# Order of work in a fused attention and dense kernel: low dense weights behind VectorE's sums, turned rows ahead of copies, last dense weights one unit later

## Chip, cores, metric

One Trainium2 chip, one core of it. The metric is the device time of one execution in microseconds. Before the change the median of 3 runs is 407.13 us (407.02 to 407.24).

## What is computed

`x` is 8 batches of 128 rows by 512 columns, `ctx` has the same shape. Everything is float32; four blocks are added to `x` one after the other:

```
x += group_attention(layernorm(x), ctx)   # p = Wp.xn, g = Wg.c; att = sum(p*g) per group; z = att * (Wz.Wt.c);
                                          # group norm of z, weight and shift; + ctx
x += layernorm(x) @ (weight_q * scale).T + bias          # first dense layer, 512 x 512
x += Wo . softmax(q k / sqrt(96)) v       # q from layernorm(x): 16 heads of 96; k, v: 4 heads, from ctx and layernorm(x)
x += fake_quant(quant8(x_rows) @ quant8(kernel) + quant16(bias))  # last dense layer, 512 x 512
```

## The kernel before, in words

All precise products split each operand into a high part (rounded to the matmul's type) and a low part (the rest), and sum three products: high by high, high by low, low by high (`products`, L104 to L106). ScalarE makes high parts by a copy, VectorE or GpSimd makes low parts by a subtraction. So each matrix that goes into TensorE passes two engines first.

The 8 batches are worked in two quads of 4. TensorE's program is one list written out by hand. Its backbone is 52 projection units (`project`, keys, values and queries; 12 matmuls each, of 512 or 384 columns) which write three PSUM banks in turn; ScalarE (`projected`, L690) and VectorE (`projected`, L1039) copy a unit out as high and low part into one of four slots, and SyncE spills the slot to DRAM; unit u + 4 needs the slot of unit u to have landed. Unit numbers: 0 to 6 context of quad 0, 7 to 13 context of quad 1, 14 to 20 keys and values of the latents of quad 0, 21 to 32 its queries, 33 to 39 keys and values of quad 1, 40 to 51 its queries. Between the units stand the other products: the group attention and its group norm (sums of groups, L1467, and of deviations, L1472), turns of normalised rows (`turn`, transposes, L1479) and the first dense layer (`ffn`, L1491 to L1493).

The chain of quad 0 through the engines, which the change touches: VectorE `group_moments` (L976 to L986) -> TensorE `deviation_sums` (L1472) -> VectorE `group_variance` (L993, L996) -> GpSimd `group_root` (L487, L489) -> VectorE `first_sum` (L1015, the sum of the residual and the scaled z; two SBUF inputs) -> `x1_statistics` (L885, L893, L897, L898; the last two have two SBUF inputs) -> GpSimd `ln_root` (L479, L481) -> ScalarE `normalise` (L669) -> TensorE `turn` (L1479) -> ScalarE `turned_high` (L688) -> VectorE `turned_low` (L1037) -> TensorE `ffn` (L1491). Beside it GpSimd multiplies the first dense weights by their scales (`dense_scaled`, L516, four pieces), ScalarE makes their high parts (`dense_high`, L650) and GpSimd their low parts (`dense_low`, L523). `ffn(0)` waits for each low piece in turn.

The last dense layer's weights are quantised during the projections: VectorE maxima (L1062) -> TensorE turn of the maxima (`kernel_maxima_rows`, L1535) -> VectorE `kernel_scales` (L1069 to L1077) -> ScalarE `kernel_diagonals` (L713, eight activations) -> TensorE `kernel_spread` (L1543) -> VectorE scaling, rounding, integers -> `kernel_done`.

Every engine runs its own list in order; semaphores join them. In both kernels the context is loaded ahead of the constants.

Of the kernel before, what the change touches and what calls it, by code (L numbers as in the profile page):

```python
# [122 lines left out]
def build(nc, x, ctx, ctx_quads, consts, ffn_w, ffn_scales, ffn_bias, w_q, w_kv, w_o,  # L123
# [75 lines left out]
    with ExitStack() as stack:  # L199
        psum = stack.enter_context(nc.psum_tensor("psum", [P, 8, D], F32))  # L200

        def sem(name):
            return stack.enter_context(nc.semaphore(name))

        def sems(names):
            return [sem(n) for n in names.split()]

        key_first, const_in, ffn_in, fbias_in, kernel_in, bias_in = sems(
            "key_first const_in ffn_in fbias_in kernel_in bias_in")
        o_in = [sem(f"o_in{u}") for u in range(O_UNITS)]  # L210
        x_in, c_in = ([sem(f"{n}{i}") for i in range(B // 2)] for n in ("x_in", "c_in"))
# [5 lines left out]
        wzt_mm, wzt_out, ffn_scaled, ffn_high, ffn_low = sems("wzt_mm wzt_out ffn_scaled ffn_high ffn_low")  # L217
        ln0_mv, ln0_rstd, ln0_done, sum_done = sems("ln0_mv ln0_rstd ln0_done sum_done")
        p_mm, p_out, g_mm, weighed, z_mm, z_out, z_seen = sems("p_mm p_out g_mm weighed z_mm z_out z_seen")
# [34 lines left out]
        def chunk(tile, u, unit=UNIT):  # L254
            return tile[:, u * unit:(u + 1) * unit]
# [27 lines left out]
        with nc.Block() as block:  # L283

            @block.sync
            def _(sp):
# [91 lines left out]
                def output_weights(first, last):  # L378
                    for u in range(first, last):
                        sp.dma_start(chunk(o_raw, u), chunk(w_o, u)).then_inc(o_in[u], 16)  # L380

# [86 lines left out]
            def _(pool):  # L468
# [14 lines left out]
                def group_root(i):  # L483

                    at = columns(quad(i))
                    pool.wait_ge(gvar_ready, i + 1)
                    s.done(nc.gpsimd.tensor_tensor(gn_t[:, at], var_eps[:, at], minus_half[:], ALU.pow))  # L487
                    s.settle()
                    nc.gpsimd.tensor_tensor(gn_s[:, at], gn_t[:, at], att_w[:, at], ALU.mult).then_inc(gn_root, 1)  # L489
# [22 lines left out]
                def dense_scaled():  # L512

                    pool.wait_ge(ffn_in, 32)
                    for k in range(KC):
                        nc.gpsimd.tensor_tensor(ffn_sb[:, k], ffn_sb[:, k], scales_sb[:, k], ALU.mult)\  # L516
                            .then_inc(ffn_scaled, 1)

                def dense_low(first, last):

                    for k in range(first, last):
                        pool.wait_ge(ffn_high, k + 1)
                        nc.gpsimd.tensor_tensor(ffn_lo[:, k], ffn_sb[:, k], ffn_hi[:, k].bitcast(F32),  # L523
                                                ALU.subtract).then_inc(ffn_low, 1)
# [45 lines left out]
                sums(0, 4)  # L570
                dense_scaled()
                group_root(0)
                dense_low(0, 3)
                ln_root(0, ln1_mv, ln1_rstd)
                dense_low(3, 4)
                ln_root(1, ln1_mv, ln1_rstd)
# [41 lines left out]
            def _(act):  # L618
# [26 lines left out]

                def dense_high():

                    for k in range(KC):
                        act.wait_ge(ffn_scaled, k + 1)
                        nc.scalar.copy(ffn_hi[:, k], ffn_sb[:, k]).then_inc(ffn_high, 1)  # L650
# [71 lines left out]
                def output_high(first, last):  # L722

                    for u in range(first, last):
                        act.wait_ge(o_in[u], 16)
                        nc.scalar.copy(chunk(o_w_hi, u), chunk(o_raw, u)).then_inc(o_split[HI], 1)  # L726
# [65 lines left out]
                nc.scalar.copy(ident16[:], ident)  # L792
                projected(4, 6)
                dense_high()
                projected(6, CTX_END[0])
                projected(CTX_END[0], CTX_END[0] + 1)
                normalise(0, ln1_rstd, ln1_done)
                projected(CTX_END[0] + 1, CTX_END[0] + 3)
                turned_high("x", 0, 2)
                normalise(1, ln1_rstd, ln1_done)  # L800
                projected(CTX_END[0] + 3, CTX_END[0] + 4)
# [28 lines left out]
                projected(CTX_END[1] + 5, KV_END[0])  # L830
                normalise(3, ln1_rstd, ln1_done)
                for b in range(4, B):
                    projected(KV_END[0] + b - 4, KV_END[0] + b - 3)
                    turned_high("x", b, b + 1)
                projected(KV_END[0] + 4, KV_END[0] + 5)
                normalise(2, lat_rstd, lat_done)
# [3 lines left out]
                for b in range(4, B):  # L840
                    projected(KV_END[0] + b + 3, KV_END[0] + b + 4)
                    turned_high("l", b, b + 1)
                projected(KV_END[0] + 11, Q_END[0] + 2)
                kernel_diagonals()
                projected(Q_END[0] + 2, Q_END[0] + 4)
                kernel_scale_copy()
                projected(Q_END[0] + 4, KV_END[1] + 2)
                for u in range(O_UNITS):
# [27 lines left out]
            def _(v):  # L876
# [28 lines left out]
                def x1_statistics(i):  # L905
                    moments(pair(i), lambda b: s.settle())
                    aggregate(pair(i), ln1_mv)
# [101 lines left out]
                def first_sum(i):  # L1009

                    v.wait_ge(sum_done, 2 * i + 2)
                    v.wait_ge(gn_root, i // 2 + 1)
                    for b in pair(i):
                        v.wait_ge(z_out, b + 1)
                        s.done(nc.vector.scalar_tensor_tensor(xs[:, b, :], z_of(b), gn_s[:, b:b + 1], xs[:, b, :],  # L1015
                                                              ALU.mult, ALU.add))

# [259 lines left out]
                projected(CTX_END[0], CTX_END[0] + 1)  # L1277
                first_sum(1)
                projected(CTX_END[0] + 1, CTX_END[0] + 2)
                x1_statistics(1)  # L1280
                turned_low("x", 0, 1)
                projected(CTX_END[0] + 2, CTX_END[0] + 3)
                turned_low("x", 1, 2)
                x_statistics(2)
# [53 lines left out]
                kernel_maxima(1)  # L1338
                projected(Q_END[0], Q_END[0] + 1)
                kernel_scales()  # L1340
                projected(Q_END[0] + 1, Q_END[0] + 2)
                bias_quantised()
                projected(Q_END[0] + 2, Q_END[0] + 4)
                kernel_scaled(0, 2)
                projected(Q_END[0] + 4, Q_END[0] + 5)
                kernel_scaled(2, 4)
                projected(Q_END[0] + 5, Q_END[0] + 6)
                kernel_rounded()
                projected(Q_END[0] + 6, KV_END[1])
                kernel_integers()  # L1350
# [55 lines left out]
            def _(pe):  # L1406
# [319 lines left out]
                for b in range(QUAD, B):  # L1726
                    project(KV_END[0] + b + 3, KV_END[0] + b + 4)
                    turn("l", b)
                project(KV_END[0] + 11, Q_END[0] + 1)
                kernel_maxima_rows()  # L1730
                project(Q_END[0] + 1, Q_END[0] + 4)
                kernel_spread()
                project(Q_END[0] + 4, N_PROJ - 5)
                head_scores(0)
# [83 lines left out]
```

## Time and profile before

| | before |
|---|---|
| median of 3 runs | 407.13 us |
| profiled execution | 407.92 us |
| its span in the profile | 406.1 us |
| TensorE busy | 389.7 us, 96% |
| VectorE busy | 273.3 us, 67% |
| ScalarE busy | 209.8 us, 52% |
| GpSimd busy | 178.3 us, 44% |
| DMA | 78.40 MB, mean 193 GB/s |

Times inside the profile are counted from the start of the span. A row of a timeline gives start, duration, engine, line, operation, tiles and, in brackets, the engine's idle time ahead of it with who ended it. The chain that ended last lies on TensorE for 74% and on VectorE for 14%.

### The profile page before, as it was taken

To read this page: it belongs to the slowest core of one execution; us is meant where nothing else is said; L and a number is where in the kernel's file an instruction comes from. 1 tells how busy PE (TensorE), PEld (TensorE's weight loads), DVE (VectorE), ACT (ScalarE), POOL (GpSimd) and SP (SyncE) were. 2 spreads that over 40 slices of the span, in tenths; PEclk is the share of its full clock that TensorE was granted. 3 is DMA by queue.
4 is the path that set the end of the run, shared out by engine and by line. 5 is a ranking of instruction groups with operands and counts; after the bars stand their busy time and mean duration, and the time that the engine had idled before them with its cause. 6 is when DMAs were issued, how large, how long until landed. Compare 5 with 4: busy or idle time off the path is not lost.

```text
span 406.1 us, 6386 instructions
## 1 busy us (share of the span) xinstructions
PE 389.7 (96%) x2148; PEld 325.8 (80%) x2148; DVE 273.3 (67%) x529; ACT 209.8 (52%) x516; POOL 178.3 (44%) x159
## 2 busy tenths in 40 slices
PE   7999899999999999999999999999999999999991
PEld 6778697789788878888888788878788888878890
DVE  3798969668454376423467477688587677868887
ACT  4773358744224324364487665565566465564330
POOL 0688667973300000084344334155546465365420
PEclk9999999999999999999999999999999999999997
DMA  7999824144455999799866764672927649321112
GB/s 260 393 388 408 324 79 174 61 128 159 128 155 159 287 401 328 234 336 329 270 229 159 190 163 110 170 175 96 238 77 198 172 137 248 105 49 39 27 60 77
DMA packets 45951, 78.40 MB, mean 193 GB/s; under 512 B 4704, under 2 KB 29280, under 8 KB 45024
## 3 DMA queue, kind: packets, MB, share of 16 engines
q1 hardware_dynamic: 45632, 77.48, 61.4%
q10 hardware_dynamic: 288, 0.52, 0.4%
q8 instruction: 17, 0.28, 0.3%
q14 instruction: 14, 0.11, 0.1%
HBM read 45.48 MB, written 29.36 MB: 184 GB/s over the span
## 4 chain that ended last, share of the span: by engine, by line
PE 74%; DVE 14%; DMA 5%; ACT 3%; SPq 2%; issue 2%; POOL 1%; DVEq 0%; ACTq 0%
PE psum L104 14%; PE psum L106 14%; PE psum L105 14%; PE psum L1578 6%; PE psum L1606 5%; PE psum L1608 4%; PE psum L1607 4%; DMA o_t<-o_t 3%; DVE xs L1015 2%; DMA cs<-in_ctx 2%; PE psum L1491 2%; PE psum L1493 2%; PE psum L1492 2%; PE psum L1440 2%; DVE stats L885 2%
## 5 line engine op out<-in xcount | busy, mean ns | idle before, releaser
L528 POOL TENSOR_TENSOR probs<-probs,small_all 128x1024 f32<-128x1024 f32 x32 | 60.6, 1895 | 82.0 <-DVE small_all L1127 82.0
L733 ACT ACTIVATE probs<-psum,small_all 128x256 f32<-128x256 f32 x128 | 59.3, 485 | 3.8 <-DVE small_all L1120 3.8
L742 ACT CAST p_t<-psum 128x512 fp32r<-128x512 f32 x64 | 34.5, 592 | 36.4 <-PE psum L1578 36.4
L1139 DVE TENSOR_TENSOR o_t<-psum,o_t 96x512 fp32r<-96x512 f32 x32 | 22.0, 686 | 43.9 <-ACT o_t L749 43.9
L1052 DVE SCALAR_TENSOR_TENSOR stage<-psum,stage 128x512 fp32r<-128x512 f32 x24 | 16.6, 692 | 41.3 <-ACT stage L702 41.3
L1132 DVE TENSOR_TENSOR p_t<-psum,p_t 128x512 fp32r<-128x512 f32 x64 | 40.8, 679 | 0.0
L1120 DVE TENSOR_REDUCE small_all<-psum 128x4 f32<-128x1024 f32 x32 | 38.8, 1212 | 2.2 <-PE psum L106 1.5
L104 PE MATMUL psum<-hid_hi,q_hi 128*128 128x512 f32 x96 | 38.2, 398 | 0.0
L106 PE MATMUL psum<-hid_hi,q_lo 128*128 128x512 f32 x96 | 37.5, 391 | 0.0
L104 PE MATMUL psum<-k_t,q_t 96*128 96x256 f32 x128 | 37.5, 293 | 0.0
L105 PE MATMUL psum<-hid_lo,q_hi 128*128 128x512 f32 x96 | 37.5, 390 | 0.0
L105 PE MATMUL psum<-k_t,q_t 96*128 96x256 f32 x128 | 36.2, 283 | 0.0
L106 PE MATMUL psum<-k_t,q_t 96*128 96x256 f32 x128 | 36.1, 282 | 0.0
L1606 PE MATMUL psum<-o_w_hi,o_t 128*128 128x512 f32 x84 | 35.5, 423 | 0.5 <-DMA o_t<-o_t 0.5
L702 ACT ACTIVATE stage<-psum 128x512 fp32r<-128x512 f32 x24 | 14.3, 597 | 40.5 <-PE psum L106 39.4
L749 ACT CAST o_t<-psum 96x512 fp32r<-96x512 f32 x32 | 18.6, 582 | 31.2 <-PE psum L106 31.2
L509 POOL TENSOR_TENSOR o_w_lo<-o_raw,o_w_hi 128x1024 fp32r<-128x1024 f32 x6 | 14.4, 2399 | 45.5 <-ACT o_w_hi L726 45.5
L1578 PE MATMUL psum<-consts_sb,probs 128*128 128x128 f32 x256 | 33.4, 273 | 0.7 <-POOL probs L528 0.7
L1608 PE MATMUL psum<-o_w_hi,o_t 128*128 128x512 f32 x84 | 33.1, 394 | 0.0
L1607 PE MATMUL psum<-o_w_lo,o_t 128*128 128x512 f32 x84 | 32.8, 391 | 0.0
L1578 PEld LDWEIGHTS psum<-consts_sb,probs 128*128 128x128 f32 x256 | 28.7, 140 | 1.6 <-POOL probs L528 1.1
L733 ACT ACTIVATION_READ_ACCUMULATOR probs<-psum,small_all 128x1 f32 x128 | 27.5, 215 | 0.0
(197 smaller groups left out, 1021.0 us busy)
## 6 DMA issues: line engine op xcount, KB each, us to landing
q_t<-q_scratch SPq DMA_DIRECT2D x32, 384.0 KB, 8.0
q_scratch<-stage SPq DMA_DIRECT2D x24, 384.0 KB, 6.2
v_scratch<-stage_v SPq DMA_DIRECT2D x16, 384.0 KB, 3.0
k_t<-k_scratch SPq DMA_DIRECT2D x8, 768.0 KB, 5.9
val<-v_scratch SPq DMA_DIRECT2D x8, 768.0 KB, 4.5
k_scratch<-stage SPq DMA_DIRECT2D x12, 384.0 KB, 3.3
q_raw<-in_w_q SPq DMA_DIRECT2D x6, 512.0 KB, 8.9
q_scratch<-stage SPq DMA_DIRECT2D x24, 128.0 KB, 6.7
```

The source lines that it names most:

```text
L104: nc.tensor.matmul(out, lh, rh, start=(i == 0), stop=False)
L105: nc.tensor.matmul(out, lh, rl, start=False, stop=False)
L106: last = nc.tensor.matmul(out, ll, rh, start=False, stop=(i == n - 1))
L528: nc.gpsimd.tensor_tensor(probs[j % 3][:], probs[j % 3][:], rinv[j % 2][:].unsqueeze(2).to_broadcast([P, G, 2 * P]), ALU.mult)\
L733: ins = nc.scalar.activation(probs[j % 3][:, h, :], scores(j)[:, h, :], ACT.Exp, bias=neg_max[j % 2][:, h:h + 1], accum_out=rsum[j % 2][:, ...
L742: nc.scalar.copy(p_t[j % 2][:, HI, c, :], bank(PT_BANK[c])).then_inc(pt_hi, 1)
L1120: nc.vector.tensor_reduce(neg_max[j % 2][:], scores(j), AX.X, ALU.max, negate=True)\
L1132: nc.vector.tensor_tensor(p_t[j % 2][:, LO, c, :], bank(PT_BANK[c]), p_t[j % 2][:, HI, c, :].bitcast(F32), ALU.subtract).then_inc(pt_lo, 1)
L1578: ins = nc.tensor.transpose(psum[:, PT_BANK[c], h * P:(h + 1) * P], probs[j % 3][:, h, c * P:(c + 1) * P], ident)
L1606: nc.tensor.matmul(bank(WO_BANK), oh, wh, start=first, stop=False)
L1607: nc.tensor.matmul(bank(WO_BANK), oh, wl, start=False, stop=False)
L1608: ins = nc.tensor.matmul(bank(WO_BANK), ol, wh, start=False, stop=last)
```

## The change

Five edits. (1) GpSimd: the low dense weights are made in three portions instead of two: piece 0 ahead of `group_root(0)`, piece 1 after VectorE's first two sums, pieces 2 and 3 after its fourth; ScalarE's `dense_high` takes a range and its pieces are placed between the copies of units 4, 5 and 6. (2) VectorE's sums count on a semaphore of their own, `summed`, and each statistics instruction waits for its own batch's sum. (3) Turned rows of quad 0 are copied and split ahead of the copy of unit 9, and the statistics of batches 2 and 3 ahead of the copy of unit 8. (4) In quad 1 ScalarE's `normalise(3)` moves behind the copy of unit 21 and the turned rows of batch 4. (5) The steps on the last dense weights (turn of the maxima, scales, bias, diagonals, spread, scaling) come one unit later. The output weights' six semaphores are given up; these loads count on the `w_in` semaphores, up to 48.

```diff
-        o_in = [sem(f"o_in{u}") for u in range(O_UNITS)]
-        ln0_mv, ln0_rstd, ln0_done, sum_done = sems("ln0_mv ln0_rstd ln0_done sum_done")
+        ln0_mv, ln0_rstd, ln0_done, sum_done, summed = sems("ln0_mv ln0_rstd ln0_done sum_done summed")
@@ SyncE
-                        sp.dma_start(chunk(o_raw, u), chunk(w_o, u)).then_inc(o_in[u], 16)
+                        sp.dma_start(chunk(o_raw, u), chunk(w_o, u)).then_inc(w_in[u], 16)
@@ GpSimd
                 dense_scaled()
+                dense_low(0, 1)
                 group_root(0)
-                dense_low(0, 3)
+                pool.wait_ge(summed, 2)
+                dense_low(1, 2)
                 ln_root(0, ln1_mv, ln1_rstd)
-                dense_low(3, 4)
+                pool.wait_ge(summed, QUAD)
+                dense_low(2, 4)
                 ln_root(1, ln1_mv, ln1_rstd)
@@ ScalarE
-                def dense_high():
+                def dense_high(first, last):
-                    for k in range(KC):
+                    for k in range(first, last):
                         act.wait_ge(ffn_scaled, k + 1)
                         nc.scalar.copy(ffn_hi[:, k], ffn_sb[:, k]).then_inc(ffn_high, 1)
-                        act.wait_ge(o_in[u], 16)
+                        act.wait_ge(w_in[u], 48)
...
-                projected(4, 6)
-                dense_high()
+                dense_high(0, 1)
+                projected(4, 5)
+                dense_high(1, 3)
+                projected(5, 6)
+                dense_high(3, 4)
                 projected(6, CTX_END[0])
                 projected(CTX_END[0], CTX_END[0] + 1)
                 normalise(0, ln1_rstd, ln1_done)
-                projected(CTX_END[0] + 1, CTX_END[0] + 3)
+                projected(CTX_END[0] + 1, CTX_END[0] + 2)
                 turned_high("x", 0, 2)
+                projected(CTX_END[0] + 2, CTX_END[0] + 3)
                 normalise(1, ln1_rstd, ln1_done)
...
-                normalise(3, ln1_rstd, ln1_done)
                 for b in range(4, B):
                     projected(KV_END[0] + b - 4, KV_END[0] + b - 3)
                     turned_high("x", b, b + 1)
+                    if b == 4:
+                        normalise(3, ln1_rstd, ln1_done)
...
-                projected(KV_END[0] + 11, Q_END[0] + 2)
+                projected(KV_END[0] + 11, Q_END[0] + 3)
                 kernel_diagonals()
-                projected(Q_END[0] + 2, Q_END[0] + 4)
+                projected(Q_END[0] + 3, Q_END[0] + 5)
                 kernel_scale_copy()
-                projected(Q_END[0] + 4, KV_END[1] + 2)
+                projected(Q_END[0] + 5, KV_END[1] + 2)
@@ VectorE
-                    moments(pair(i), lambda b: s.settle())
+                    moments(pair(i), lambda b: v.wait_ge(summed, b + 1))
...
-                        s.done(nc.vector.scalar_tensor_tensor(xs[:, b, :], z_of(b), gn_s[:, b:b + 1], xs[:, b, :],
-                                                              ALU.mult, ALU.add))
+                        nc.vector.scalar_tensor_tensor(xs[:, b, :], z_of(b), gn_s[:, b:b + 1], xs[:, b, :],
+                                                       ALU.mult, ALU.add).then_inc(summed, 1)
...
                 first_sum(1)
+                x1_statistics(1)
                 projected(CTX_END[0] + 1, CTX_END[0] + 2)
-                x1_statistics(1)
-                turned_low("x", 0, 1)
+                turned_low("x", 0, 2)
                 projected(CTX_END[0] + 2, CTX_END[0] + 3)
-                turned_low("x", 1, 2)
...
-                projected(Q_END[0], Q_END[0] + 1)
+                projected(Q_END[0], Q_END[0] + 2)
                 kernel_scales()
-                projected(Q_END[0] + 1, Q_END[0] + 2)
+                projected(Q_END[0] + 2, Q_END[0] + 3)
                 bias_quantised()
-                projected(Q_END[0] + 2, Q_END[0] + 4)
+                projected(Q_END[0] + 3, Q_END[0] + 5)
                 kernel_scaled(0, 2)
-                projected(Q_END[0] + 4, Q_END[0] + 5)
+                projected(Q_END[0] + 5, Q_END[0] + 6)
                 kernel_scaled(2, 4)
-                projected(Q_END[0] + 5, Q_END[0] + 6)
+                projected(Q_END[0] + 6, KV_END[1])
                 kernel_rounded()
-                projected(Q_END[0] + 6, KV_END[1])
                 kernel_integers()
@@ TensorE
-                project(KV_END[0] + 11, Q_END[0] + 1)
+                project(KV_END[0] + 11, Q_END[0] + 2)
                 kernel_maxima_rows()
-                project(Q_END[0] + 1, Q_END[0] + 4)
+                project(Q_END[0] + 2, Q_END[0] + 5)
                 kernel_spread()
-                project(Q_END[0] + 4, N_PROJ - 5)
+                project(Q_END[0] + 5, N_PROJ - 5)
```

## Rows read from the trace of the kernel before

**Rows 1.** The page, part 1: busy us, share of the span, instructions

```profile
PE 389.7 (96%) x2148; PEld 325.8 (80%) x2148; DVE 273.3 (67%) x529; ACT 209.8 (52%) x516; POOL 178.3 (44%) x159
```

**Rows 2.** Waits of TensorE: who waits for whom, us in total, times, longest

```profile
PE psum L1491 <- DVE ln_t L1037: 1.4, 2, 0.9
...
PE psum L1479 <- ACT t L669: 0.9, 1, 0.9
...
PE psum L1535 <- DVE k_max L1062: 0.6, 1, 0.6
```

**Rows 3.** Timeline, VectorE and GpSimd, 32 to 36 us

```profile
32.16 2.27 POOL L516 TENSOR_TENSOR ffn_sb<-ffn_sb,scales_sb 128x512 f32<-128x512 f32 x1
33.92 0.53 DVE L979 SCALAR_TENSOR_TENSOR small_all<-mv,small_all 128x4 f32<-128x4 f32 x1
34.40 1.28 POOL L516 TENSOR_TENSOR ffn_sb<-ffn_sb,scales_sb 128x512 f32<-128x512 f32 x1
34.48 1.22 DVE L981 SCALAR_TENSOR_TENSOR small_all<-small_all 128x4 f32<-128x4 f32 x1
35.73 0.16 DVE L983 SCALAR_TENSOR_TENSOR small_all<-small_all,mv 128x4 f32<-128x4 f32 x1
```

**Rows 4.** Timeline, TensorE and GpSimd, 35.9 to 37 us

```profile
35.95 0.38 PE L1472 MATMUL psum<-small_all,consts_sb 128*128 128x4 f32 x2
36.91 1.02 POOL L487 TENSOR_TENSOR small_all<-small_all 128x4 f32<-128x4 f32 x1 [1.24 <-DVE small_all L996]
```

**Rows 5.** Timeline, VectorE: the sums of quad 0, one of quad 1

```profile
38.32 1.69 DVE L1015 SCALAR_TENSOR_TENSOR xs<-z_sb,small_all,xs 128x512 f32<-128x512 f32 x1 [0.94 <-POOL small_all L489]
39.93 1.77 DVE L1015 SCALAR_TENSOR_TENSOR xs<-z_sb,small_all,xs 128x512 f32<-128x512 f32 x1
43.42 0.16 DVE L898 SCALAR_TENSOR_TENSOR small_all<-mv,k_ones 128x2 f32<-128x2 f32 x1
44.42 0.75 DVE L1015 SCALAR_TENSOR_TENSOR xs<-z_sb,small_all,xs 128x512 f32<-128x512 f32 x1
91.61 0.74 DVE L1015 SCALAR_TENSOR_TENSOR xs<-t,small_all,xs 128x512 f32<-128x512 f32 x1
```

**Rows 6.** Timeline, TensorE, ScalarE and VectorE, 44 to 50 us

```profile
44.26 0.39 PE L106 MATMUL psum<-hid_hi,kv_lo 128*128 128x512 f32 x1
44.66 0.81 ACT L669 ACTIVATE t<-xs,small_all 128x512 f32<-128x512 f32 x1 [4.83 <-POOL small_all L481]
45.53 1.36 PE L1479 MATMUL psum<-consts_sb,t 128*128 128x128 f32 x8 [0.89 <-ACT t L669]
48.64 0.34 PE L106 MATMUL psum<-kv_hi,hid_lo 128*128 128x384 f32 x1
49.11 0.68 DVE L1037 TENSOR_TENSOR ln_t<-psum,ln_t 128x512 fp32r<-128x512 f32 x1
49.85 0.50 PE L1491 MATMUL psum<-ffn_hi,ln_t 128*128 128x512 f32 x1 [0.87 <-DVE ln_t L1037]
```

**Rows 7.** Timeline, ScalarE and TensorE, 99 to 104 us

```profile
99.96 1.52 ACT L669 ACTIVATE t<-xs,small_all 128x512 f32<-128x512 f32 x2 [1.27 <-POOL small_all L481]
102.39 0.39 PE L106 MATMUL psum<-hid_hi,q_lo 128*128 128x512 f32 x1
103.34 0.50 PE L1491 MATMUL psum<-ffn_hi,ln_t 128*128 128x512 f32 x1 [0.56 <-DVE ln_t L1037]
```

**Rows 8.** Timeline, TensorE and ScalarE, 148 to 157 us; last, busy time by stretch

```profile
148.41 0.66 PE L1535 MATMUL psum<-consts_sb,k_max 128*128 128x128 f32 x4 [0.56 <-DVE k_max L1062]
152.44 0.59 ACT L704 CAST stage<-psum 128x512 fp32r<-128x512 f32 x1 [3.32 <-DMA q_scratch<-stage]
152.92 2.46 ACT L713 ACTIVATE k_diag<-consts_sb,small_all 128x128 f32<-128x128 f32 x8
156.50 1.88 PE L1543 MATMUL psum<-k_diag,k_ones 128*128 128x512 f32 x4
143.00:153.00 10.00, 9.44 (x44) 7.54 (x43) 7.14 (x10) 1.78 (x5) 0.00 (x0) 1.00 1.06 401
```

## Prediction

> **What bounds the kernel now.** I read the page first. TensorE is busy for 96% of the span [rows 1], so a change of order can only win back the few gaps that TensorE has, and only if they don't reappear later. The second view is TensorE's waits: outside the first microseconds three of its waits are touched by this diff: 0.9 us for rows that ScalarE normalises, 1.4 us in two parts for turned rows that VectorE splits, and 0.6 us for the maxima of the last dense weights [rows 2]. The third view is the timeline around each gap. In it I count a gap from the start where the next matmul could have begun (last start plus the usual spacing, 0.23 us for 512 columns, 0.17 us for 384) to where it did begin, because the listed idle time begins at a modelled end.
>
> - First turn: the last product starts at 44.26, the turn at 45.53 [rows 6]: 45.53 - 44.49 = 1.04 us lost.
> - Quad 0, first dense product: 48.64 and 49.85 [rows 6]: 49.85 - 48.81 = 1.04 us.
> - Quad 1, first dense product: 102.39 and 103.34 [rows 7]: 103.34 - 102.62 = 0.72 us.
> - Turn of the weights' maxima at 148.41, idle 0.56 us [rows 8]; with the same 0.16 us between modelled end and possible start as in the gaps above, 0.72 us.
>
> Together 3.52 us: no version of these reorderings can gain much more.
>
> **Why the first two gaps are there.** VectorE and GpSimd stand in each other's way when VectorE reads two SBUF tensors. The tiny L979 and L981 (4 columns) last 0.53 and 1.22 us, and each ends where GpSimd's running multiply ends: 33.92 + 0.53 = 34.45 against 32.16 + 2.27 = 34.43, and 34.48 + 1.22 = 35.70 against 34.40 + 1.28 = 35.68. The next one, L983, lasts 0.16 us since GpSimd then has nothing to do [rows 3]. The same holds for the sums of `first_sum`: 1.69 and 1.77 us while the low dense weights run beside them, 0.74 us in quad 1 where nothing does [rows 5]. The rows thus say that a blocked instruction waits for the whole running instruction. The Trainium skill (SBUF — State Buffer, Who interferes with whom) says the same of a VectorE instruction with two SBUF inputs, and adds that issue order decides who blocks; by that rule the part of this change that starts a low weight early stalls VectorE and the whole sum is the forecast's 404.9 us; without it the sum would be rival (a)'s 403.7 us. Both are worked out below from rows alone.
>
> **Part 1, the low dense weights (GpSimd, L573 to L576).** Removed: the three low weights beside the sums. The two sums of batches 0 and 1 run from 38.32 to 39.93 + 1.77 = 41.70, 3.38 us; alone they take 0.66 + 0.75 = 1.41 us [rows 5] (0.66 is the spacing of two such sums; I take it a little under the 0.74 of one). Gain on VectorE: 1.97 us.
>
> Added: `dense_low(0, 1)` now stands right after the multiplies and ahead of `group_root(0)`, and its high part is ready, since ScalarE makes it as soon as the first multiply is through. So it starts at about 35.66 and holds until 35.70 + 1.25 = 36.95 (a subtract of this size alone is like the multiply of 1.28 [rows 3]). VectorE's L983 is issued at 35.73 [rows 3], has two SBUF inputs, and so ends at 36.97 in place of 35.89: 1.08 us late. Behind it in VectorE's queue are the rest of the group moments, the copy of unit 5 and the group variance, all of the quad's chain; who waits is TensorE, whose deviation product starts at 35.95 [rows 4], 0.06 us after L983: it has no slack, so 1.08 us is a new gap there. `group_root(0)`, at 36.91 now [rows 4], starts at 37.99. The bounds of this cost are 0 (GpSimd takes the port after L983) and 1.3 us (one whole subtract). I take 1.08, since L981 in the same spot is blocked in just that way.
>
> Net on the chain: first sum at 38.32 + 1.08 = 39.40, second ends 40.81 instead of 41.70, 0.89 us early. The per-batch wait `summed` lets the first statistics start before the second sum has drained; I take 0.1 us, bounds 0 and 0.15. `ln1_mv` then comes at about 42.55 instead of 43.42 + 0.16 = 43.58 [rows 5]. The one low weight released by `summed` = 2 runs 40.87 to 42.15, beside statistics with one input, and is over before the next two-input instruction at about 42.3. The normalised rows start at 44.66 now [rows 6], then at 43.63; the first is done 0.81 later, 44.44. TensorE, 1.08 us late, wants it at 44.49 + 1.07 = 45.56. So the first gap is gone, but its place is taken by the one at the deviation product: the turn is at 45.56 against 45.53, gain 0.
>
> **Part 2, turned rows ahead of copies.** TensorE reaches the first dense product at 48.81 + 0.03 = 48.84. Is VectorE's split ready? The second pair of sums starts 44.42 - 43.58 = 0.84 us after `ln1_mv` [rows 5], so at 43.39, and ends at 44.80. `summed` = 4 then releases two low weights, 44.86 to 47.4. The statistics follow at once; their L897 (two SBUF inputs) is issued at about 46.3 and is blocked until 47.42, L898 ends 47.50. Then one copy (0.60 spacing) and the split of batch 0 (0.68 [rows 6]): done at 48.78. That is 0.06 us ahead of need, which is no reserve, but the gap falls from 1.04 to about 0.1. The last low weight, at 47.4, is wanted after 49.5; ScalarE's turned copy of batch 0 is ready at about 47. The copy of unit 9 behind the turned rows is wanted only by unit 12, some 10 us later. Gain 0.95 us; bounds 0.6 (split 0.35 late) and 1.04. The ScalarE side costs nothing: the copy of unit 5 comes 1.1 us later than now behind two high weights, at 35.0, and VectorE wants it after 36.0; unit 6 is after the fourth high weight in both.
>
> **Part 3, quad 1.** `normalise(3)` takes 1.52 us at 99.96, and the copy of unit 21 and the turned rows stand behind it [rows 7], though both are ready from 99.9. Moved behind them, the split of batch 4 is done near 101.4, TensorE wants it at 102.62: the gap of 0.72 us goes whole. The two normalised batches come 0.55 us later and are wanted by turns some 6 us on. `first_sum(2)` and `(3)` have no GpSimd work beside them, so `summed` gives them 0.1 us that nobody waits for.
>
> **Part 4, last dense weights one unit later.** Unit 34 (2.74 us of products) now covers the wait for the maxima, which are ready at 148.37: gap of 0.72 us gone. But `kernel_scales` now stands behind the copy of unit 34 on VectorE. ScalarE makes that copy at 152.44, having waited 3.32 us for the spill of the same slot to land [rows 8], while the DMA engines are busy for the whole stretch [rows 8]. In the clock of before: copy done for VectorE at 153.06, scales 153.67 to 154.97, eight diagonals (2.46 [rows 8]) to 157.49. TensorE's spread, at 156.50 now [rows 8], follows three units of which one K unit has become a V unit (0.6 shorter), and 2.74 more ahead, less the gap: about 157.88. The slack shrinks from 1.1 to 0.4 us. `kernel_rounded` moves behind one copy; the scores want it 10 us and more later. Removing `o_in` costs and gives nothing: the same six transfers count on `w_in`.
>
> **The sum.** 0 + 0.95 + 0.72 + 0.72 = 2.39 us, less 0.15 for the small slacks at the split and the spread = 2.2 us. The profiled execution took 407.92 us with a span of 406.1, 0.8 us over the median of the runs, so the difference is carried over: 406.1 - 2.2 = 403.9 of span, 407.13 - 2.2 = 404.9 us. The later stages (softmax, output) wait for TensorE's own products, so they should shift whole.
>
> **Rivals.** (a) No collision at L983: GpSimd's early weight slips between. Then all four gaps go, 3.4 us, 403.7 us. Against it: L979 and L981. Chance 0.10. (b) Part is given back: the split for the first dense product is 0.3 or more late, the spread waits for its diagonals, or the moves of the attention output, behind loads of keys and queries, land no earlier. Gain 0.9 to 1.8, about 405.7 us. For it: slacks of 0.1 and 0.4 us. Chance 0.22. (c) The chain collides more than once, for instance also `L897` of the first pair against the second low weight (1.1 us), so that the first two gaps stay: gain 0 to 0.8, 406.7 us. Chance 0.10. (d) Slower: the landing that unit 34's copy waits for is set by the full DMA queue and not by TensorE, so it does not come earlier with it but later. TensorE stalls from 0.4 us of lateness on; from 2.2 + 0.4 = 2.6 us on the kernel is slower than before, and at 3.6 us it is at 408.1 us. Against it: the loads that fill the queue are themselves released by TensorE's products. Chance 0.05. The forecast keeps 0.53.
>
> **How the numbers follow.** A measurement here can tell about 0.2%, 0.8 us. Faster by more: the forecast, (a), (b) nearly whole: 0.84; within: (c) and a rest, 0.11; slower 0.05. Range for 8 in 10: from (a)'s side 403.7 to (b)'s far end at 406.2.
>
> **What would show it.** L983 at some 1.2 us and a wait of TensorE for VectorE at L1472 of about 1 us; the first four sums at 0.75 us; low weights at 1.3 us; second L897 near 1.1 us; no wait at L1479, at most 0.3 at L1491, none at L1535, none at L1543. If L983 takes 0.16 us, (a) holds; a wait at L1543 means (b) or (d).

## The result and the profile after

The changed kernel takes 405.71 us, median of 6 runs (404.79 to 406.61), against 407.21 us of the kernel before (6 runs, 407.02 to 407.62): ratio 0.996, 95% interval 0.9945 to 0.9976, 1.5 us faster. Measured twice more beside the kernel before it gave 404.78 against 407.35 us (ratio 0.9944, 0.993 to 0.9958) and 404.87 against 407.17 us (0.9945, 0.9933 to 0.9957), 2.3 to 2.6 us faster. The forecast was 2.2.

| | before | after |
|---|---|---|
| median, first measurement | 407.21 us | 405.71 us |
| profiled execution | 407.92 us | 404.79 us |
| its span | 406.1 us | 402.7 us |
| TensorE busy | 389.7 us (96%) | 389.0 us (97%) |
| VectorE busy | 273.3 us | 271.5 us |
| GpSimd busy | 178.3 us | 176.9 us |

The spans differ by 3.4 us, but the profile of before is of an execution slower than all of the runs above (407.92 us) and that of after is of the fastest of six. So the first thing to settle was what the two profiles may be compared in. Waits of TensorE, profile after (who waits for whom, us in total, times, longest), against [rows 2]:

```profile
PE psum L104 <- DVE hid_lo L923: 1.3, 2, 1.1
PE psum L1477 <- DVE small_all L990: 1.1, 1, 1.1
PE psum L1435 <- DVE k_ones L1257: 1.0, 1, 1.0
PE psum L104 <- DVE cs_lo L932: 0.7, 1, 0.7
PE psum L1583 <- POOL probs L527: 0.7, 2, 0.4
```

All three waits of [rows 2] are gone from the list: none for the normalised rows, none for the turned rows, none for the maxima. One is new: 1.1 us for VectorE's L990, the deviation product, which is L983 of before. It can be seen arising on the timeline, VectorE, GpSimd and TensorE, 34 to 37 us, to be set against [rows 3] and [rows 4] (in the timelines rows between those shown are left out):

```profile
34.30 1.30 POOL L515 TENSOR_TENSOR ffn_sb<-ffn_sb,scales_sb 128x512 f32<-128x512 f32 x1
34.40 1.22 DVE L988 SCALAR_TENSOR_TENSOR small_all<-small_all 128x4 f32<-128x4 f32 x1
35.54 1.29 POOL L522 TENSOR_TENSOR ffn_lo<-ffn_sb,ffn_hi 128x512 fp32r<-128x512 f32 x1
35.66 1.19 DVE L990 SCALAR_TENSOR_TENSOR small_all<-small_all,mv 128x4 f32<-128x4 f32 x1
36.90 0.27 PE L1477 MATMUL psum<-small_all,consts_sb 128*128 128x4 f32 x1 [1.10 <-DVE small_all L990]
```

L990 on four columns lasts 1.19 us in place of 0.16, and ends at 36.85, with GpSimd's subtract at 36.83. The Trainium skill (SBUF — State Buffer, Who interferes with whom) says that a VectorE instruction with two SBUF inputs and a GpSimd instruction that reads SBUF exclude each other for a whole instruction, and that who issues first decides. These rows agree: the subtract is issued at 35.54, L990 at 35.66.

The chain behind it, same view, 39 to 49 us, against [rows 5] and [rows 6]:

```profile
39.26 0.75 DVE L1022 SCALAR_TENSOR_TENSOR xs<-z_sb,small_all,xs 128x512 f32<-128x512 f32 x1 [1.01 <-issue]
39.93 0.74 DVE L1022 SCALAR_TENSOR_TENSOR xs<-z_sb,small_all,xs 128x512 f32<-128x512 f32 x1
40.75 1.29 POOL L522 TENSOR_TENSOR ffn_lo<-ffn_sb,ffn_hi 128x512 fp32r<-128x512 f32 x1 [1.59 <-DVE xs L1022]
42.26 0.15 DVE L905 SCALAR_TENSOR_TENSOR small_all<-mv,k_ones 128x2 f32<-128x2 f32 x1
43.50 0.82 ACT L671 ACTIVATE t<-xs,small_all 128x512 f32<-128x512 f32 x1 [2.72 <-POOL small_all L480]
45.20 0.39 PE L106 MATMUL psum<-hid_hi,kv_lo 128*128 128x512 f32 x1
45.99 1.29 POOL L522 TENSOR_TENSOR ffn_lo<-ffn_sb,ffn_hi 128x512 fp32r<-128x512 f32 x1
46.19 1.11 DVE L904 SCALAR_TENSOR_TENSOR small_all<-mv,k_ones 128x2 f32<-128x2 f32 x1
47.89 0.67 DVE L1044 TENSOR_TENSOR ln_t<-psum,ln_t 128x512 fp32r<-128x512 f32 x1
48.24 0.34 PE L106 MATMUL psum<-kv_hi,hid_lo 128*128 128x384 f32 x1
48.62 0.50 PE L1496 MATMUL psum<-ffn_hi,ln_t 128*128 128x512 f32 x1
```

The sums last 0.75 us each, not 1.7. The normalised rows start at 43.50 instead of 44.66. TensorE alone at the turn:

```profile
45.44 1.03 PE L1484 MATMUL psum<-consts_sb,t 128*128 128x128 f32 x8
46.23 0.42 PE L104 MATMUL psum<-kv_hi,hid_hi 128*128 128x384 f32 x1
```

It takes the turn 0.24 us behind its last product, without a wait, and the eight transposes last 1.03 us instead of the 1.36 of [rows 6]: in the kernel before TensorE stopped a second time inside them, for the rows of the second batch. The first dense product is at 48.62 instead of 49.85. L904 is blocked for 1.11 us by the last low weight, as forecast, and the split, which stands behind it, ends at 48.56. TensorE could have started the product at 48.24 + 0.17 = 48.41, so 0.2 us of the second gap's 1.04 is left; the list of waits does not show it, since the idle time counted from the modelled end of 48.58 is only 0.04 us.

Quad 1 and the last dense weights, TensorE and ScalarE, against [rows 7] and [rows 8]:

```profile
98.88 0.58 ACT L690 CAST ln_t<-psum 128x512 fp32r<-128x512 f32 x1
99.34 1.53 ACT L671 ACTIVATE t<-xs,small_all 128x512 f32<-128x512 f32 x2
101.15 0.39 PE L106 MATMUL psum<-hid_hi,q_lo 128*128 128x512 f32 x1
101.38 0.39 PE L1496 MATMUL psum<-ffn_hi,ln_t 128*128 128x512 f32 x1
...
148.06 0.39 PE L106 MATMUL psum<-hid_hi,kv_lo 128*128 128x512 f32 x1
148.29 0.27 PE L1540 MATMUL psum<-consts_sb,k_max 128*128 128x128 f32 x1
150.72 0.59 ACT L706 CAST stage<-psum 128x512 fp32r<-128x512 f32 x1 [3.28 <-DMA q_scratch<-stage]
152.07 0.59 ACT L706 CAST stage<-psum 128x512 fp32r<-128x512 f32 x1 [0.77 <-DMA q_scratch<-stage]
153.28 2.46 ACT L715 ACTIVATE k_diag<-consts_sb,small_all 128x128 f32<-128x128 f32 x8 [0.62 <-DVE small_all L1084]
155.50 0.34 PE L106 MATMUL psum<-kv_hi,hid_lo 128*128 128x384 f32 x1
155.79 1.98 PE L1548 MATMUL psum<-k_diag,k_ones 128*128 128x512 f32 x4
```

Both products follow the last one at the usual 0.23 us. The spread of the diagonals has no reserve: the diagonals end at 155.74, the spread starts at 155.79, 0.12 us later than it could (155.50 + 0.17). Two landings now stand ahead of the diagonals on ScalarE. In this execution it is the first of them that counts: the scales (L1084) wait for VectorE's copy of unit 34, which waits for ScalarE's at 150.72, and the diagonals start as soon as the scales are there.

Where the time goes is best read as how far TensorE is ahead of the kernel before at the same product, from the starts in both profiles: 0.1 us behind at the start (the first loads), -0.95 at the deviation product, +1.23 at the first dense product, +2.12 after the first dense product of quad 1, +2.90 once both kernels have unit 34 and the turn of the maxima behind them, +2.68 at 162 us and still at 225 us, and +3.46 from the output product of the third head group (229.35 in the kernel before) on.

### The profile page after: what moved, and what is told of

It is laid out like the page before. It is cut to its first block, busy times and chain, and to the rows that moved or that the text cites. A ratio compares the mean times of both kernels' runs of the same rounds, so it can differ in the third digit from the quotient of the medians.

```text
span 402.7 us, 6388 instructions
## 1 busy us (share of the span) xinstructions
PE 389.0 (97%) x2148; PEld 326.3 (81%) x2148; DVE 271.5 (67%) x529; ACT 209.8 (52%) x516; POOL 176.9 (44%) x159
## 4 chain that ended last, share of the span: by engine, by line
PE 85%; DVE 8%; ACT 2%; DMA 2%; issue 1%; SPq 1%; POOL 0%; DVEq 0%
PE psum L104 17%; PE psum L106 17%; PE psum L105 17%; PE psum L1583 6%; PE psum L1611 5%; PE psum L1613 5%; PE psum L1612 5%; DMA cs<-in_ctx 2%; PE psum L1496 2%; PE psum L1498 2%; PE psum L1497 2%; PE psum L1445 2%; PE psum L1484 2%; PE psum L1656 2%; ACT probs L735 1%
```

## The experiments

**e1: the changed kernel once more.** No edit.

> The changed kernel once more, for the spread of its times and a second profile. Its first profile is of its fastest execution (404.79 us), and TensorE is 2.68 us ahead of the kernel before from 162 to 226 us, then 3.46 us, as the wait for the moved attention output at the first output product (0.5 us idle in the kernel before) is gone in it. Theory A (the extra 0.8 us is a matter of how the DMA queue stands in one execution): the gain up to 200 us is 2.6 to 2.7 us again, and a wait at that product comes back in a slower execution. Theory B (the copy of unit 34 waits for a landing and the scales stand behind it, so the landing now sets TensorE's spread): up to 150 us the gain is 2.0 us again, and the spread's wait varies by 0.5 us and more. Time 404.8 to 406.6 us by both.

404.78 us (404.45 to 406.18) against 407.35. In the profile (execution of 404.45 us) the stall at the deviation product is there again with 1.1 us, the attention output again isn't waited for, and the diagonals end 0.30 us ahead of their spread.

**e5: the kernel before once more.** No edit.

> The kernel before once more, for a second profile of it. Its first profile was of its slowest execution of six (407.92 us against a median of 407.2), the changed kernel's of its fastest. Theory A (the wait for the moved attention output, 0.56 us idle, is in some executions and not in others): in this profile that wait may be gone, and the span is then 405.3 us in place of 406.1. Theory D (the wait belongs to the old order and the change removes it): it is there again, 0.5 us.

407.22 us (406.89 to 407.67, 10 runs), against 407.59 us (29 runs) of the same kernel run beside it: two medians of one kernel can differ by 0.4 us. Its profile is of an execution of 406.99 us, with a span of 405.2 instead of 406.1 us. Waits of TensorE in it:

```profile
PE psum L1491 <- DVE ln_t L1037: 1.4, 2, 0.9
...
PE psum L1479 <- ACT t L669: 0.9, 1, 0.9
...
PE psum L1535 <- DVE k_max L1062: 0.6, 1, 0.6
```

The three waits of [rows 2] are the same. The 0.5 us that TensorE waited in the first profile of before for the moved attention output is not there: 227.95 to 228.42 it goes on without a wait. The expectation calls this the first output product; it is that of the third head group of batch 0, and the first is at 217.04 in the kernel before, without a wait in any profile. So theory A holds: the wait belongs to single executions, and 0.8 us of the 3.4 us between the first two spans are not the change's. Like for like, e5's 405.2 against e9's 402.6 us is 2.6 us.

**e8: the first part alone.** On the kernel before: GpSimd's order, the split `dense_high`, the sums' own semaphore; none of the other reorderings.

```diff
+                dense_low(0, 1)
                 group_root(0)
-                dense_low(0, 3)
+                pool.wait_ge(summed, 2)
+                dense_low(1, 2)
                 ln_root(0, ln1_mv, ln1_rstd)
-                dense_low(3, 4)
+                pool.wait_ge(summed, QUAD)
+                dense_low(2, 4)
```

> The kernel before with the first part alone: one low dense weight ahead of the group root, the others behind the sums, the high parts between the copies, the sums on their own semaphore. My steps: L983's counterpart blocked for 1.2 us and TensorE waiting 1.1 us at the deviation product; no wait for the first turn; the first dense product 0.9 to 1.2 us earlier than before, since the split of batch 0 is done near 48.3 without the reordering of the turned rows as well; 0.9 to 1.2 us faster than before. Rival (the reordering of turned rows is what closes the second gap): only 0.3 us faster or none.

406.09 us (406.08 to 406.31) against 407.59: ratio 0.9963 (0.9951 to 0.9975), 1.5 us; against e5's 407.22, the same kernel on the same chip, it is 1.1 us, and 0.9 to 1.2 was expected. Timeline, VectorE and TensorE:

```profile
45.41 0.69 DVE L1060 TENSOR_TENSOR stage<-psum,stage 128x512 fp32r<-128x512 f32 x1 [0.85 <-ACT stage L706]
46.02 1.28 DVE L890 BATCH_NORM_STATS2 stats<-xs 128x6 f32<-128x512 f32 x2
47.61 0.16 DVE L902 SCALAR_TENSOR_TENSOR small_all<-mv,k_ones 128x2 f32<-128x2 f32 x1
47.76 0.68 DVE L1042 TENSOR_TENSOR ln_t<-psum,ln_t 128x512 fp32r<-128x512 f32 x1
48.50 0.50 PE L1496 MATMUL psum<-ffn_hi,ln_t 128*128 128x512 f32 x1
...
101.67 0.50 PE L1496 MATMUL psum<-ffn_hi,ln_t 128*128 128x512 f32 x1 [0.29 <-DVE ln_t L1042]
```

Here the copy of unit 8 stands ahead of the statistics. That shifts L902 to 47.61, behind the last low weight, so it isn't blocked, and the split is done at 48.44, 0.12 us earlier than in the changed kernel, whose start was 0.13 us later (deviation product at 36.90, here at 36.77). So the first part closes the second gap by itself, to the same 0.2 us, and the reordering of the turned rows (my part 2) is worth nothing that can be seen. In quad 1 the wait is 0.29 us idle where it was 0.56, and TensorE gains 0.27 us on e5 there: this part gains in that quad too.

**e2: no low weight ahead of the group root.**

```diff
-                dense_low(0, 1)
                 group_root(0)
                 pool.wait_ge(summed, 2)
-                dense_low(1, 2)
+                dense_low(0, 1)
                 ln_root(0, ln1_mv, ln1_rstd)
                 pool.wait_ge(summed, QUAD)
-                dense_low(2, 4)
+                dense_low(1, 3)
                 ln_root(1, ln1_mv, ln1_rstd)
+                dense_low(3, 4)
```

> No low dense weight ahead of the group root: piece 0 after the first two sums, pieces 1 and 2 after the fourth, piece 3 behind the second root. If a blocked VectorE instruction is what stalls TensorE at the deviation product: L990 back from 1.19 to 0.16 us, TensorE's wait there (1.10 us) gone, the first dense product 1.0 us earlier (47.6 in place of 48.6) and the whole 1.0 us faster than the changed kernel, about 404.7 us against 405.7. Rival (the dense products wait for the low pieces, now later, and the gap only moves): the first dense product at 48.4 or later, the same time within 0.3 us.

403.86 us (403.57 to 404.91), 0.92 us under e1 (404.78) on the same chip; ratio to the kernel before 0.9922 (0.9909 to 0.9936). Timeline:

```profile
35.77 0.16 DVE L990 SCALAR_TENSOR_TENSOR small_all<-small_all,mv 128x4 f32<-128x4 f32 x1
35.98 0.27 PE L1477 MATMUL psum<-small_all,consts_sb 128*128 128x4 f32 x1
45.27 1.12 DVE L904 SCALAR_TENSOR_TENSOR small_all<-mv,k_ones 128x2 f32<-128x2 f32 x1
47.71 0.50 PE L1496 MATMUL psum<-ffn_hi,ln_t 128*128 128x512 f32 x1
225.54 0.50 PE L1611 MATMUL psum<-o_w_hi,o_t 128*128 128x512 f32 x1 [0.29 <-DMA o_t<-o_t]
```

L990 is short again, the stall is gone, and the first dense product is at 47.71. One subtract of 1.29 us, put ahead of a chain in which TensorE has no slack, costs the kernel 0.9 us. L904 is still blocked, by the third subtract. Its split ends at 47.66 and the dense product starts 0.25 us later than it could (47.29 + 0.17 = 47.46), so by these rows the block costs a quarter of a us here, as it does in the changed kernel; no run tests this by itself. In this execution (404.47 us) 0.29 us idle stand at the output product of the third head group; there and at the spread TensorE gives back 0.8 of the 1.1 us that it is ahead of e9.

**e4: the last dense weights as before.** The five reorderings of part 4 undone on VectorE, ScalarE and TensorE:

```diff
-                project(KV_END[0] + 11, Q_END[0] + 2)
+                project(KV_END[0] + 11, Q_END[0] + 1)
                 kernel_maxima_rows()
...
-                projected(Q_END[0], Q_END[0] + 2)
+                projected(Q_END[0], Q_END[0] + 1)
                 kernel_scales()
```

> The changed kernel with the steps on the last dense weights one unit earlier again, as in the kernel before. My sum: the wait of TensorE for the maxima (0.56 us idle, 0.7 us lost) returns and the kernel is 0.7 us slower than the changed one, about 406.4 us. Theory B: the median stays at 405.7 or falls, since the landing is off the path again, and the times lie as close together as those of the kernel before (0.6 us).

405.39 us (405.21 to 405.70), 0.61 us over e1. The wait for the maxima is back with 0.6 us idle. So part 4 is worth about 0.6 us, near the sum's 0.72 less a small slack. The runs lie within 0.5 us, as theory B had said; the median didn't fall.

**e12: quad 1 as before.**

```diff
+                normalise(3, ln1_rstd, ln1_done)
                 for b in range(4, B):
                     projected(KV_END[0] + b - 4, KV_END[0] + b - 3)
                     turned_high("x", b, b + 1)
-                    if b == 4:
-                        normalise(3, ln1_rstd, ln1_done)
```

> The changed kernel with the normalisation of batches 6 and 7 ahead of the turned rows again. By my third part TensorE's wait at the first dense product of quad 1 comes back (0.56 us idle in the kernel before) and the kernel is 0.7 us slower than the changed one. The kernel with the first part alone showed only 0.3 us idle there, so if the sums' own semaphore already wins a part in this quad as well, the loss is 0.4 us.

405.67 us (405.41 to 405.75), 0.80 us over e9 of the same chip. TensorE stands 0.04 us behind e9 up to the first dense product of quad 1, 0.50 at it, 0.63 a few matmuls later, as the first matmul after a wait is followed 0.34 us later instead of 0.23, 0.84 from 162 us on, and 1.02 once the output product of the third head group is done. So a listed idle time of 0.30 us cost 0.6 us there, 0.2 more came at the spread of the diagonals, and 0.2 at the moved attention output.

```profile
102.04 0.50 PE L1495 MATMUL psum<-ffn_hi,ln_t 128*128 128x512 f32 x1 [0.30 <-DVE ln_t L1043]
```

**e3 and e10: the diagonals off the landings.** The scales ahead of the copy of unit 34 on VectorE, the diagonals ahead of the copy of unit 35 on ScalarE.

```diff
-                projected(Q_END[0], Q_END[0] + 2)
+                projected(Q_END[0], Q_END[0] + 1)
                 kernel_scales()
-                projected(Q_END[0] + 2, Q_END[0] + 3)
+                projected(Q_END[0] + 1, Q_END[0] + 3)
...
-                projected(KV_END[0] + 11, Q_END[0] + 3)
+                projected(KV_END[0] + 11, Q_END[0] + 2)
                 kernel_diagonals()
-                projected(Q_END[0] + 3, Q_END[0] + 5)
+                projected(Q_END[0] + 2, Q_END[0] + 5)
```

> The changed kernel with the scales of the last dense weights ahead of the copy of unit 34 on VectorE and the diagonals ahead of the copy of unit 35 on ScalarE, so that a spill's landing is out of the way to TensorE's spread. Theory B (that dependence makes the spread of the times and costs the median): spread of the times back to some 0.5 us, median 0.5 to 1 us below the changed kernel's, near 404.9 us. Theory A (the spread comes from elsewhere): times as the changed kernel's within 0.3 us and as far apart (1.8 us).

404.74 us (404.46 to 405.05), e1 404.78 us (404.45 to 406.18).

> The changed kernel a third time, beside the next two. In the profile of e6 (the changed kernel up to 213 us) TensorE waited 0.5 us for the diagonals at the spread and stood 0.8 us behind the first profile of the changed kernel by 160 us; in the two profiles of the changed kernel itself it did not. Theory B (the copy of unit 34, and behind it the scales, wait for a landing that comes later in some executions): the times of this kernel lie over a range of 1.5 us and more, from 404.5 to 406.5 us, and the median is 0.4 to 1 us above that of e10. Theory A (all of the scatter is the wait for the moved attention output): median and range as those of e10.

404.87 us (404.64 to 405.51).

> The kernel of e3 again: scales ahead of the copy of unit 34, diagonals ahead of the copy of unit 35. Theory B: 404.5 to 405.2 us, a range of under 0.8 us, the median at least 0.4 us under e9's. Theory A: as e9's.

405.00 us (404.47 to 405.10). The medians are the same both times, so theory B falls as an account of the median. The ranges are narrower without the landing (0.6 and 0.6 us against 1.7 and 0.9 us, and 1.8 in the first measurement), which is what B says of single executions; but e12, which keeps the landing, has 0.34 us in five runs, so the ranges show nothing for sure.

**e6: the third head's moves ahead of the loads of batch 2.** On the changed kernel, SyncE's list:

```diff
-                        if g == 2 and b + 2 < B:
+                        if g == (3 if b == 0 else 2) and b + 2 < B:
                             load_k(b + 2)
                             load_q(b + 2)
```

> The changed kernel with the loads of keys and queries of batch 2 issued one head later, behind the third head's moves, so that these moves don't stand behind 2.25 MB of loads. Theory A: the moves that landed after 9.5 us land after some 2 to 3 us, the first output product can't wait for them any more, and the times lie closer together (within 0.8 us instead of 1.8) at the low end, about 404.7 us. Rival: the spread is in the first loads (the first product starts at 7.5 to 8.1 us in the profiles so far); then the times stay as far apart.

407.17 us (406.16 to 409.43, 12 runs) against 407.59: 0.9991 (0.9974 to 1.0007), the whole gain of the change lost. The moves did get out of the way: the third head group's first one landed 1.9 us after its issue (216.57 to 218.45) instead of 9.6 (216.09 to 225.65 in the profile after). But the loads came too late. Waits of TensorE:

```profile
PE psum L104 <- DMA q_t<-q_scratch: 1.7, 1, 1.7
...
PE psum L1548 <- ACT k_diag L715: 0.5, 1, 0.5
```

I had thought only of the queue ahead of the moves, not of what the loads themselves need behind a later issue. In the profile after, the first of batch 2's queries are issued at 213.95, land at 220.25 and are read at 223.65; here they are issued at 219.10, land at 226.23 and are read at 226.28. The run shows another thing by chance: up to 213 us this kernel is the changed one, and in this execution the spread waited 0.5 us for the diagonals. ScalarE:

```profile
150.79 0.59 ACT L706 CAST stage<-psum 128x512 fp32r<-128x512 f32 x1 [3.47 <-DMA q_scratch<-stage]
153.63 0.59 ACT L706 CAST stage<-psum 128x512 fp32r<-128x512 f32 x1 [2.25 <-DMA q_scratch<-stage]
154.11 2.45 ACT L715 ACTIVATE k_diag<-consts_sb,small_all 128x128 f32<-128x128 f32 x8
```

The copy of unit 35 waited for a landing until 153.63, 1.56 us later than in the profile after (152.07), and the diagonals stand behind it. So rival (b)'s mechanism is real in single executions. Here it is the copy of unit 35 that carries it, not that of unit 34, which I had named; in the profiles after and e2, where the spread is 0.12 and 0.17 us late, the diagonals start right behind the scales, and there it is the copy of unit 34.

**e7: all three edits together.**

> Three edits on the changed kernel together: no low dense weight ahead of the group root, scales of the last dense weights off the landing, and the third head's moves ahead of the loads of batch 2. If the first is worth the stall it removes and its gain was given back in part at the moves (0.3 us idle in that run's profile), this one keeps it: 1.0 us under the changed kernel's fast executions, about 403.5 us. Rival: the moves wait in the queue anyway and it stays at 403.9 us as with the first edit alone.

407.23 us (404.82 to 408.12, 12 runs), 0.9976 (0.996 to 0.9993) of the kernel before. 1.4 us of wait for the query loads; the same mistake.

**e11: e2 and e3 together, loads left alone.**

> Low weights behind the sums (e2) and scales early (e3), without the move of the loads, which cost 1.4 to 1.7 us at the first scores of batch 2 in e6 and e7. The stall of 1.1 us at the deviation product goes, the landing is off the path: 0.8 us below e10, about 403.8 us. Rival (the wait for the moved attention output takes back what is won): equal to e10.

404.03 us (403.72 to 404.59) against 407.17: ratio 0.9924 (0.9912 to 0.9937), 0.84 us under e9, whose runs all lie above (404.64 to 405.51). TensorE stands 0.84 us ahead of e9 from the first dense product up to the output product of the third head group, and 0.72 after it. e2 (403.86) and e11 are alike: the gain is e2's edit. They are the two versions that are faster than the changed kernel.

## Why the prediction came out as it did

The forecast of 404.9 us lies 0.8 us under the first median of 405.71, inside the range; that median is rival (b)'s number. The two later measurements (404.78, 404.87) lie on the forecast. That is in part luck: two of the terms were wrong in what they stand for and made up for each other. Its steps:

- **Part 1, the collision at L983.** Forecast: L983 ends 1.08 us late, TensorE waits as long, the turn at 45.56. Measured: 1.19 us long, a wait of 1.10, the turn at 45.44. The gain was not 0, though: the turn itself is 0.33 us shorter, a stop inside it that I had not counted. e2 takes the subtract away and wins 0.92 us, so the cause is shown, and rival (a) is out. Rival (c), a collision of the first pair's L904 with the second low weight, didn't happen: it lasts 0.16 us (its partner L905 stands above), GpSimd having ended at 42.04. The second pair's L904 is blocked as forecast, and 0.2 us of the gap behind it is left where I had put about 0.1.
- **Part 2, the wrong owner.** I gave the 0.95 us of the second gap to the turned rows ahead of the copies. e8 has the gap closed without them, at 48.50. The step that failed was to work out the split's time only for the new order: in the old order L904's counterpart comes after the low weights and is not blocked, which makes up for the copy ahead of it. The size came out near by two errors: up to the first dense product TensorE gains 1.13 us (1.23 and the 0.10 from the start taken off), of which 0.33 is the shorter turn and 0.8 this gap, against my 0 and 0.95.
- **The sums' semaphore.** I wrote that its 0.1 us in quad 1 is waited for by nobody. It gives 0.12 us for each pair (from the first sum of a pair to its first statistics 1.44 us before, 1.32 after), 0.24 on the chain, and e8's wait fell from 0.56 to 0.29 us. So TensorE was waiting for it.
- **Part 3.** Forecast 0.72 us; measured 0.88 (TensorE from +1.24 to +2.12 us): the 0.72, and 0.16 of slower restart after a wait, which I had left out. But 0.27 of it is the semaphore's, as e8 shows. The reordering by itself is worth the 0.6 us that e12 loses at this place; the rest of e12's 0.80 arose later.
- **Part 4.** Forecast 0.72 less a small slack: +2.12 to +2.90, then 2.68 behind the spread, e4 0.61 us. The spread's slack, 0.4 us by my sum, is none in the first profile, 0.30 us in e1's and 0.52 in e9's: it hangs on when a landing lets ScalarE copy. I had left out that the copy of unit 35 stands ahead of the diagonals too. The mechanism of rival (b) at this place cost 0.2 us in the profiles after, e2 and e12 and 0.6 us in e6's; that of rival (d) never reached its size.
- **Later stages.** In the three profiles of the changed kernel they did shift whole. The 0.8 us more between the first two spans is the wait for the moved attention output, there or not by execution, as e5 shows; I had taken the first span of 406.1 us for the usual one, so my span of 403.9 us was 1.2 us over the measured 402.7. The same wait costs TensorE 0.5 us in e2's profile, 0.4 in e10's, 0.3 in e8's, 0.2 in e12's and 0.1 in e11's. So the third of rival (b)'s conditions is real as well: part of a gain can be given back there.

What stays open: why the first measurement of the changed kernel has a median 0.9 us over the other two. The two waits that come and go (they cost TensorE up to 0.6 us at the diagonals and up to 0.8 at the attention output) and the first loads (TensorE's place at 20 us differs by 0.36 us between the three profiles of this kernel) could fill it together; no profile of one of its slow executions exists. Nor was a version run that takes only L904's block out of the changed kernel.

## What to carry to other kernels

Before an instruction of GpSimd is pulled forward into its idle time, look at which VectorE instructions with two SBUF inputs are issued while it runs, and how much slack TensorE has behind them: four columns can wait as long as 512. Work out a step's time in the old order too, or its gain goes to the wrong edit. And compare profiles of like executions: the same kernel's span differed by 0.9 us here, a third of the change.

## What the runs showed of the hardware that I had not expected

A wait of TensorE costs more than its listed idle time: at e12's product 0.30 us idle, 0.6 us lost; 0.16 of the difference lies between the possible start and the modelled end, the rest in the restart (0.34 us to the next start instead of 0.23). With the DMA engines at 106% of busy share over ten microseconds [rows 8], the landing of one and the same spill came 1.55 us later in one execution than in another (issued at 143.26 and landed at 152.00 in the profile after, 143.29 and 153.55 in e6's), and postponing 2.25 MB of loads behind one head's moves cost TensorE 1.7 us at the scores that read them.
